# A selective-scan mixer and two feed-forward layers: a fifth state driven by TensorE, eleven by GpSimd, the chunk's order laid out anew, and two seams rearranged

**Profile.** How to read it: one execution, slowest core, us unless ns; L and a number is a source line. 1 busy time by engine, 2 the same in 40 slices (tenths; PEclk the granted TensorE clock), 3 DMA queues, 4 the chain that set the end, 5 groups by cost and what they waited for, 6 DMA issues and landing times. The chain is left out here.

```text
span 3740.8 us, 53922 instructions
## 1 busy us (share of the span) xinstructions
PE 3263.4 (87%) x15426; PEld 2203.4 (59%) x15426; DVE 3316.0 (89%) x3482; ACT 2724.1 (73%) x5202; POOL 2691.5 (72%) x2141
## 2 busy tenths in 40 slices
PE   5888889898988889798989888898779998889998
PEld 2555555555555556555555555555557776656776
DVE  3999998998999899999989998999976887976886
ACT  5887786787779678877977786788755654775653
POOL 3999998999899999989998998999931111561100
PEclk7999999999999999999999999999999999989999
DMA  3020211202020211202020211202020113641112
GB/s 138 10 96 18 97 61 47 89 18 90 19 96 20 96 52 55 90 18 89 19 97 18 97 50 57 89 18 80 34 94 18 69 53 127 228 185 51 69 36 85
DMA packets 83668, 259.01 MB, mean 69 GB/s; under 512 B 15212, under 2 KB 24044, under 8 KB 73092
## 3 DMA queue, kind: packets, MB, share of 16 engines
q1 hardware_dynamic: 82564, 254.04, 18.9%
q10 hardware_dynamic: 768, 1.05, 0.1%
HBM read 213.12 MB, written 41.95 MB: 68 GB/s over the span
## 5 line engine op out<-in xcount | busy, mean ns | idle before, releaser
L952 POOL TENSOR_TENSOR slot<-dtu,b_rep 128x512 f32<-128x512 f32 x1152 | 1450.5, 1276 | 100.7 <-PE ysum L451 100.0
L749 ACT ACTIVATE state<-dt,aneg 128x512 f32<-128x512 f32 x1152 | 786.4, 688 | 297.8 <-DVE slot L1061 253.9
L451 PE MATMUL ysum<-ident,slot 128*128 128x128 f32 x6144 | 839.7, 281 | 98.4 <-DVE slot L1061 66.0
L962 POOL TENSOR_TENSOR slot<-slot,c_rep 128x512 f32<-128x512 f32 x672 | 853.9, 1276 | 76.9 <-ACT carry L758 64.2
L451 PEld LDWEIGHTS ysum<-ident,slot 128*128 128x128 f32 x6144 | 717.1, 145 | 321.5 <-issue 172.6
L1061 DVE TENSOR_TENSOR slot<-state,c_rep 128x512 f32<-128x512 f32 x864 | 578.2, 671 | 0.0
L1053 DVE TENSOR_TENSOR_SCAN slot<-state,carry,slot 128x512 f32<-128x512 f32 x288 | 359.9, 1266 | 27.9 <-POOL slot L952 18.6
L1053 DVE TENSOR_TENSOR_SCAN slot<-state,slot 128x512 f32<-128x512 f32 x288 | 343.1, 1208 | 45.5 <-ACT state L749 43.3
L1053 DVE TENSOR_TENSOR_SCAN state<-state,carry,slot 128x512 f32<-128x512 f32 x288 | 363.6, 1275 | 0.7 <-issue 0.6
L1053 DVE TENSOR_TENSOR_SCAN state<-state,slot 128x512 f32<-128x512 f32 x288 | 347.2, 1216 | 1.9 <-ACT state L749 1.5
L569 PE MATMUL state<-diag_b,dtu_t 128*128 128x128 f32 x1536 | 224.1, 292 | 128.2 <-DVE slot L1061 71.2
(11 more groups left out here) (265 smaller groups left out, 6172.1 us busy)
## 6 DMA issues: line engine op xcount, KB each, us to landing
c_rep<-rows_of_b_and_c SPq DMA_DIRECT2D x64, 1024.0 KB, 4.9
xres_l<-between_layers SPq DMA_DIRECT2D x18, 1536.0 KB, 9.9
b_rep<-rows_of_b_and_c SPq DMA_DIRECT2D x32, 768.0 KB, 4.1
xn_l<-between_layers SPq DMA_DIRECT2D x13, 1536.0 KB, 7.1
b_rep<-rows_of_b_and_c SPq DMA_DIRECT2D x16, 1024.0 KB, 4.7
between_layers<-y SPq DMA_DIRECT2D x10, 1536.0 KB, 6.3
xn<-in_x SPq DMA_DIRECT2D x16, 768.0 KB, 4.5
xres<-in_x SPq DMA_DIRECT2D x16, 768.0 KB, 4.5
```

Source lines behind the costliest of these rows:

```text
L451: last = mm(ysum[:, cols], slot[:, (NS * k + n) % SLOTS, cols], ident[:], start=first and j == 0, stop=final, is_transpose=True, skip_grou ...
L749: af(state[:, (NS * k + n) % BANKS], dt[:, k], ACT.Exp, scale=aneg[:, k, n:n + 1]).then_inc(exp_done, 1)
L952: tt(slot[:, q % SLOTS], dtu[:, k % 2], b_rep[:, b_row(n)], ALU.mult).then_inc(dbu_done, 1)
L962: tt(slot[:, q % SLOTS], slot[:, q % SLOTS], c_rep[:, n], ALU.mult).then_inc(pool_mult_done, 1)
```

**Old kernel.**

| | before |
|---|---|
| median of 3 executions | 3740.67 us (3735.48 to 3741.78) |
| the profiled execution's own time | 3742.58 us |
| its span in the trace | 3740.8 us |
| mean granted TensorE clock | 0.954 |
| PE / DVE / ACT / POOL busy | 3263.4 / 3316.0 / 2724.1 / 2691.5 us |

**Computes.**

```
# layer 0, mixer: 768 inner channels, 16 states, 1024 steps an image
xz = xseq @ in_proj_w.T;  xin, z = split(xz)
u = silu(causal_conv3(xin) + conv_b)
dt, Bm, Cm = split(u @ x_proj_w.T);  dt = softplus(dt @ dt_proj_w.T + dt_proj_b)
A = -exp(A_log)
def step(h, (dt_t, B_t, C_t, u_t)):                 # h: channels x 16 states
    h = exp(dt_t[..., None] * A) * h + (dt_t * u_t)[..., None] * B_t[:, None, :]
    return h, einsum('bdn,bn->bd', h, C_t)
y = (ys + u * D) * silu(z);  x = x + y @ out_proj_w.T
# feed-forward, both layers: weights sign(W - mean) in 5 groups, groupwise absmax quantization
t = t + bitlinear(gelu(bitlinear(layernorm(t), W1, b1)), W2, b2)
# layer 1, convolution: 48 positions of 8 channels
x = x + depthwise_conv5x5(displace(layernorm_channels(x), round(offset)), gaussian(offset - round(offset)))
```

**Patch.**

`PE_N` gets state 14, driven by a diagonal of B like 7 and 15, so GpSimd drives eleven states and not twelve; `b_rep` loses a plane and `diag_b` gains one. The order in which the diagonals are set is now taken from `DIAG_AT` (`diag_order`). The constants that place the pieces of a chunk are set anew. At the end of the mixer the first mean is taken in the last step, the variances come before the last output projections, and only the first of the five signs of W1 is taken there: the other four are taken in the next block. The wait for the mixer's last store moves from the end of its block into the next one, to those that need it (`xres` and `y2` change places in SBUF for it). At the second seam the sum of a convolution image gets a buffer of its own (the place of `rstd`), and one transposition of the convolution (`turn_of_d`) is issued apart from its scaling.

```diff
@@ -27,30 +27,30 @@
 POOL_N, POOL_LAG = (0, 1, 2, 4, 7, 9, 10), 6
-PE_N, TURN_N, SCALE_AHEAD, SCALED = (7, 11, 13, 15), (11, 13), 6, 2
-SUM_AT = (5, 4, 5, 7, 8, 8, 10, 11, 12, 13, 14, 12, 12, 13, 15, 15)
-
-COPY_Y, TURN_Y_AT, GATED_Y_AT = 5, (29, 38, 56, 72, 80, 1), (33, 40, 59, 76, 83, 3)
+PE_N, TURN_N, SCALE_AHEAD, SCALED = (7, 11, 13, 14, 15), (11, 13), 6, 2
+SUM_AT = (6, 7, 7, 3, 8, 10, 10, 10, 12, 15, 15, 11, 14, 15, 15, 15)
+
+COPY_Y, TURN_Y_AT, GATED_Y_AT = 5, (27, 35, 51, 74, 81, 1), (32, 40, 55, 76, 84, 1)
 Y_IN = (BX, BZ, BY, BX, BX, BZ)
 OUT_AT, OUT_PER = (0, 1, 9), (3, 1, 1)
-OUT_IN, RES_AT = (BX, BY, BX), (11, 14, 20)
-LAST_OUT_IN, EARLY_OUT_AT, LATE_OUT_AT = (BX, BY, BZ), (86, 82, 84), (87, 88, 89)
+OUT_IN, RES_AT = (BX, BY, BX), (9, 16, 19)
+LAST_OUT_IN, EARLY_OUT_AT, LATE_OUT_AT = (BX, BY, BZ), (87, 82, 84), (88, 89, 90)
 X_SUM_AT = 86
-MEAN_AT, CENTER_AT, SQUARE_AT, VAR_AT, RSTD_AT, SCALE_AT = 16, 20, 26, 25, 31, 29
-GATE_AT, GATE_IN = (18, 20, 36, 45, 66, 70), (BX, BZ, BY, BX, BY, BZ)
-IN_AT, IN_IN = (28, 31, 32, 38, 43, 47), (BY, BZ, BX, BX, BY, BZ)
-CONV_IN_AT, CONV_AT = (36, 37, 39, 47, 50, 54), (34, 35, 38, 45, 49, 51)
-SILU_AT = (31, 41, 56, 79)
+MEAN_AT, CENTER_AT, SQUARE_AT, VAR_AT, RSTD_AT, SCALE_AT = 15, 22, 26, 23, 30, 28
+GATE_AT, GATE_IN = (20, 22, 35, 49, 64, 70), (BX, BZ, BY, BX, BY, BZ)
+IN_AT, IN_IN = (30, 32, 33, 35, 45, 47), (BY, BZ, BX, BX, BY, BZ)
+CONV_IN_AT, CONV_AT = (34, 37, 39, 48, 49, 53), (35, 36, 37, 49, 51, 52)
+SILU_AT = (31, 41, 56, 80)
 SILU_CONV, SILU_GATE = ((), (0, 1, 2), (3, 4, 5), ()), ((0, 1), (2,), (3,), (4, 5))
-XP_AT, XP_COPY_AT = 54, 59
-DT_AT, DT_IN = (56, 58, 63, 67, 4, 15), (BX, BY, BZ, BX, BZ, BZ)
-DT_READ_AT = (62, 65, 72, 74, 12, 24)
-DT_ADD_AT = (70, 72, 76, 93, 21, 30)
+XP_AT, XP_COPY_AT = 51, 59
+DT_AT, DT_IN = (56, 57, 63, 70, 2, 18), (BX, BY, BZ, BX, BZ, BZ)
+DT_READ_AT = (61, 63, 73, 77, 8, 23)
+DT_ADD_AT = (66, 75, 81, 95, 10, 40)
 EARLY = 4
 DT_U_AT = 4
-TURN_U_AT, COPY_U_AT = (87, 8, 28, 39, 58, 77), (95, 18, 33, 49, 67, 82)
-TURN_B_AT, COPY_B_AT = 82, 85
-DIAG_AT = (94, 4, 6, 7)
+TURN_U_AT, COPY_U_AT = (90, 9, 30, 39, 60, 75), (95, 18, 34, 47, 64, 85)
+TURN_B_AT, COPY_B_AT = 84, 92
+DIAG_AT = (94, 94, 0, 15, 5)
 HALO_AT = 20
@@ -80,6 +80,10 @@
     return [n for n in PE_N if n not in TURN_N]
+
+
+def diag_order():
+    return sorted(range(len(diag_n())), key=lambda i: ((DIAG_AT[PE_N.index(diag_n()[i])] + NS) % STEPS, i))
 
@@ -146,6 +150,7 @@
         acc = sb("acc", [P, 3, T])
+        xres = sb("xres", [P, CT, T])
         u.append(sb("u1", [P, KT, T]))
@@ -314,7 +318,6 @@
             store(B - 1, 1)
-            sp.wait_ge(x_stored, 16 * NCHUNK)
 
@@ -552,7 +555,7 @@
                     if q < NS:
-                        pe.wait_ge(diag_b_set, len(diag_n()) * c + diag_n().index(n) + 1)
+                        pe.wait_ge(diag_b_set, len(diag_n()) * c + diag_order().index(diag_n().index(n)) + 1)
                 if (q < BANKS) == (h == 1):
@@ -573,6 +576,8 @@
                 for q in range(STEPS):
+                    if not after and q == STEPS - 1:
+                        lead_mean(0)
                     for s in range(q - 2 * NS + 1, q + 1):
@@ -645,14 +650,14 @@
                     sum_state(NCHUNK - 1, KT - 1, n)
-            lead_mean(0)
             lead_mean(1)
             turn_y(NCHUNK - 1, 1, KT - 1)
             lead_var(0)
-            for m in range(CT):
-                out_proj(NCHUNK - 1, 1, m, (KT - 1,), LAST_OUT_IN)
             lead_var(1)
+            out_proj(NCHUNK - 1, 1, 0, (KT - 1,), LAST_OUT_IN)
+            out_proj(NCHUNK - 1, 1, 1, (KT - 1,), LAST_OUT_IN)
             lead_total()
+            out_proj(NCHUNK - 1, 1, 2, (KT - 1,), LAST_OUT_IN)
 
@@ -896,7 +901,7 @@
             copy_b(0, 0)
-            for i in range(len(diag_n())):
+            for i in diag_order():
                 set_diag(0, 0, i)
@@ -908,11 +913,10 @@
             lead_rstd(0)
+            lead_rstd(1)
             for m in range(CT):
                 residual(NCHUNK - 1, m, LAST_OUT_IN)
-            lead_rstd(1)
-            for q in range(GROUPS):
-                lead_sign(q)
+            lead_sign(0)
 
@@ -1128,11 +1132,13 @@
             gated_y(NCHUNK - 1, 1, KT - 1)
-            for q in range(GROUPS):
+            for q in range(3):
                 lead_sum(q)
             lead_scale(0)
+            lead_sum(3)
+            lead_sum(4)
+            lead_scale(1)
             lead_means()
-            lead_scale(1)
 
@@ -1173,8 +1179,8 @@
         TILE = HW * 4
-        places = [("w1", CT * HID * 4), ("xn", CT * TILE), ("w2", MT * DM * 4), ("hid", MT * TILE), ("sq", CT * TILE),
-                  ("rstd", TILE), ("xres", CT * TILE), ("y2", CT * TILE), ("shared", 17 * TILE)]
+        places = [("w1", CT * HID * 4), ("xn", CT * TILE), ("w2", MT * DM * 4), ("y2", CT * TILE), ("hid", MT * TILE), ("sq", CT * TILE),
+                  ("rstd", TILE), ("xres", CT * TILE), ("shared", 17 * TILE)]
         arena = ctx.enter_context(nc.sbuf_tensor("arena", [P, sum(n for _, n in places) // 4], F32))
@@ -1205,7 +1211,7 @@
         xsum = (put("xsum_0", [P, HW], "shared", 6 * TILE), put("xsum_1", [P, HW], "shared", 4 * TILE))
-        xsum_d = (xsum[0], put("xsum_d", [P, HW], "shared", 19 * TILE // 2))
+        xsum_d = [xsum[0], rstd] + [put("xsum_d", [P, HW], "shared", 19 * TILE // 2)] * (B - 1)
         gl = (put("gl_0", [P, AHEAD, HW], "shared", 7 * TILE, F32R), put("gl_1", [P, AHEAD, HW], "shared", 11 * TILE, F32R))
@@ -1316,6 +1322,8 @@
                     sp.wait_ge(stored, 16 * (MOVED[d] + 1))
+                if d < B and MOVED[d] == B - 1:
+                    sp.wait_ge(lead.x_stored, 16 * NCHUNK)
                 if d == B:
@@ -1494,7 +1502,7 @@
                         pe.wait_ge(means_done, GROUPS + 3)
-                    mm(ph[h][:], mean_w[:], xsum_d[d > 0][:, half(h)], start=True, stop=True).then_inc(mean_d, 1)
+                    mm(ph[h][:], mean_w[:], xsum_d[d][:, half(h)], start=True, stop=True).then_inc(mean_d, 1)
 
@@ -1623,7 +1631,9 @@
                     act.wait_ge(down_full, MT * (f + 1))
-                    if f == FIRST[1]:
+                    if f == 0:
+                        act.wait_ge(lead.x_stored, 16 * NCHUNK)
+                    elif f == FIRST[1]:
                         act.wait_ge(stored_d, 16 * B)
@@ -1738,8 +1748,14 @@
             take_high(0, 1)
+            sign1(0, 1)
             act.wait_ge(bias_in, 64)
             for m in range(MT):
+                if m == 1:
+                    sign1(0, 2)
+                if m == 2:
+                    sign1(0, 3)
+                    sign1(0, 4)
                 if m == 3:
@@ -1930,6 +1946,7 @@
                     blocks_rest()
+                    turn_of_d(0)
                 if more:
@@ -2008,6 +2025,8 @@
                                     ph[h][:].unsqueeze(1).broadcast_to([P, CT, T]), ALU.mult).then_inc(normed_d, 1)
+
+            def turn_of_d(d):
                 if d < B:
@@ -2061,6 +2080,7 @@
                 scale_of_d(d + 1)
+                turn_of_d(d + 1)
                 if d == TOTAL_IN:
@@ -2132,10 +2152,10 @@
                 elif d == 1:
-                    pool.wait_ge(down_full, DOWNS)
+                    pool.wait_ge(rstd_d, HALVES)
                 else:
                     pool.wait_ge(mean_d, HALVES * d)
-                o, a = xsum_d[d > 0], xd[d % 2]
+                o, a = xsum_d[d], xd[d % 2]
                 tt(o[:], a[:, 0], a[:, 1], ALU.add).then_inc(x_summed_d, 1)
                 pool.wait_ge(x_summed_d, 2 * d + 1)
                 tt(o[:], o[:], a[:, 2], ALU.add).then_inc(x_summed_d, 1)
```

More of the change, by code:

```diff
@@ L125, in __init__ @@
         self.x_first = [sem(f"x_first{h}") for h in range(HALVES)]
-        self.w2_in, self.x_summed = sem("w2_in"), sem("x_summed")
+        self.w2_in, self.x_summed, self.x_stored = sem("w2_in"), sem("x_summed"), sem("x_stored")
         self.mean_full, self.centered, self.squared, self.var_full = (
@@ L164, in mixer @@
         halo_bias = sb("halo_bias", [P, KT, 2])
-        xres = sb("xres", [P, CT, T])
         sq = xres
@@ L197, in mixer @@
         x_loaded = [sem("x_loaded0"), sem("x_loaded1")]
-        xres_loaded, x_stored = sem("xres_loaded"), sem("x_stored")
+        xres_loaded, x_stored = sem("xres_loaded"), lead.x_stored
         mean_full, centered, squared, var_full = sem("mean_full"), sem("centered"), sem("squared"), sem("var_full")
```

**After the run.** Change in run time: -0.44%.

The changed kernel takes 3723.36 us (median of 6, 3719.43 to 3727.99) against 3740.14 us of the kernel before (6, 3735.48 to 3745.16). The ratio is 0.9956, with a 95% interval from 0.9946 to 0.9966: 17 us faster, beyond the interval, where 54 us had been forecast. The two profiled executions differ by 18.8 us of span. The table divides that at two places: where the mixer's last product on VectorE ends, and where the first split (`xl`) of the next block starts.

The account below looks back on a forecast made before the run. VectorE was taken to bound the mixer, so only its idle time could be won: 3741 less 45 us in the mixer and 9 at the seams gives 3687 us, range 3625 to 3745.

Parts of the forecast that it names:

- the direction: Whole kernel: faster by over 0.2%, chance 0.78; within 0.2%, 0.08; slower, 0.14.
- the bound: First mixer, 300 to 2400 us: VectorE sets the end, its work unchanged; only 122 us idle there can be won.
- the seam: After the mixer, 2760 to 2770 us: moving VectorE's and TensorE's waits away is worth about 6 us.
- the signs and the norm: Seam after the mixer: VectorE and TensorE wait for these, part of the seam's 6 us.
- the last store: Seam after the mixer: VectorE and TensorE also wait for this store, part of the seam's 6 us.
- The second seam: Later seam: moving such waits away is worth about 3 us.
- GpSimd was to lose 122 us: Mixer: 96 multiplies of 1276 ns come off GpSimd, 122 us, about 95 of them in the stretch.
- the mixer's term: First mixer: a gain of 45 us out of some 155 us of VectorE's idle time.
- GpSimd's part of VectorE's idle time: Mixer: with slack on GpSimd, 17 us of VectorE's waits, plus perhaps the issue gaps, should go.
- the new order should more than absorb: Mixer chunks: sums, reads and projections, spread for five drives, outweigh TensorE's fuller load; no separate size given.
- The doubling of the waits for TensorE's drives: Mixer: TensorE comes late, VectorE's 60 us of waits double; about 3787 us; slower had chance 0.14.
- four matmuls a drive: Mixer: four more 128x128 matmuls per tile, each near 292 ns, put 112 us onto TensorE.

**Why the prediction was wrong.**

**The main cause of the measured outcome.** The change made the kernel 17 us faster: by the traces 10.4 us in the mixer, 5.9 at the seam behind it, the rest (2.5) within what the end of the kernel scatters by. The mixer runs 16 chunks of 168 us. It gave so little because most of VectorE's idle time stands at a chunk's head (the last quarter of the way from one centring of the input to the next, around the border of two chunks), where TensorE is full and works in order. In the other three quarters VectorE's idle time fell from 3.66 to 1.64 us a chunk, some 32 us over the mixer; at the head it grew from 5.66 to 7.04, some 22 us. The net is 0.6 us a chunk, 8 us in the fourteen chunks counted, and the mixer's two ends give the other 2. With nine of TensorE's products of a chunk's head left out (7.7 us a chunk) the changed kernel took 3686.94 us, 36 us less; with as many left out in the middle, 3736.04, 13 us more. That shows the head as what limits the changed kernel. That the fifth state itself fills the head is read from the traces alone: with the new order and four states the idle time, the loop's jumps set aside, was 2.6 us in the three quarters and the two parts' sum the same to 0.1 us (8.78 and 8.68 us a chunk).

**Right: the direction, the bound, the seam.** VectorE's work was to stay as it is, and did (3316.0 to 3316.2 us), so that only its idle time could be won. The seam after the mixer was put at 6 us; it was 5.9. Of what VectorE was said to wait for there, the signs and the norm were right (waits of 3.34 us for the sums of the signs, and of 1.61 and 1.00 for the norm, became one of 0.58); the wait where the last store had been named stayed, 3.36 us before and 2.95 after. The second seam was put at 3; no run shows it beyond scatter. GpSimd was to lose 122 us and lost 118.

**Wrong: the mixer's term.** The prediction took 45 us of the 155 us that VectorE was idle in the mixer; it measured 10. This is the step that failed, and three readings went into it. (A drive is the term dt·u·B that a scan adds, made by GpSimd for most states and by TensorE for the rest.)

First, "GpSimd's part of VectorE's idle time, 17 us, should go". The line of waits for GpSimd was four waits of 4.15 to 4.40 us, and beside it stood two for "issue" of 4.56 and 4.80 us: together 26.5 us, six waits about 337 us apart, one at each jump back of the mixer's loop over two chunks. The changed kernel has six as well, 26.5 us in sum, now put down to issue and to ScalarE; with the seams alone changed, and GpSimd's work as before, all six were put down to issue (30.7 us). GpSimd's name was on them by chance. With the fifth state given to TensorE in the old order, and the seams as changed, the kernel took 3740.33 us, against 3735.25 without that state: taking work off GpSimd paid nothing by itself, and its waits grew from 157 to 249.5 us in 2100.

Second, "the new order should more than absorb" TensorE's load. It did so outside the head and not at it. From 300 to 2400 us all of VectorE's waits for TensorE rose from 74.7 to 79.4 us, and what went were waits for ScalarE's decays, from 16.4 to 3.9 us (jumps left out), which the prediction did not name. The doubling of the waits for TensorE's drives, named as the way to a slower kernel, did not come either: 60.5 became 49.9. By time the new order needs the fifth state: with four states it took 3731.47 us, with five 3723.36. I had read VectorE's waits as a sum over 2100 us and not by their place in the chunk; TensorE had 21 us of idle time a chunk before, and none of it in the last two twelfths.

Third, TensorE's added load was put at four matmuls a drive, 112 us. Such a drive is eight instructions whose durations overlap; their group's busy time rose by 90 us (224.1 to 314.5), TensorE's by 51 in all. Some 12 of the 39 us between the two are the clock, which stood at half speed for 225 us of the mixer and not for 249; the rest is not settled. This error did not lift the forecast gain, but a sum over the whole mixer could not have told it anyway: what counted was how much of the load came at the head.

**A theory that fell on the way.** The gated product of a chunk's last tile, moved to step 1, shows 26.4 us of new waits. Put back to step 3 the kernel took 3724.78 us: the waits before it fell from 26.4 to 0.8 us, and those before the scans that take TensorE's drives rose by 24. That wait is where TensorE's lateness shows, not a cost of its own.

**What to carry to other kernels.**

Before pricing what an idle engine can win, place its waits within the period of the loop, and look at which other engine has no idle time in that place: a wait is worth having only where the full engine is relieved. Near-equal waits at the period of a loop point to the loop, whichever engine the profile names. And a wait that a one-line move takes away is not a gain until the next wait behind it has been looked at.

**What the runs showed of the hardware.**

**At each jump back of the loop VectorE idles.** The wait is 4.2 to 4.8 us before and 3.5 to 4.9 us after, at all six jumps. VectorE's timeline at such a place, before:

```profile
907.34 3.63 DVE L1053 TENSOR_TENSOR_SCAN slot<-state,carry,slot 128x512 f32<-128x512 f32 x3 [4.80 <-issue]
```

and after:

```profile
901.80 3.63 DVE L1057 TENSOR_TENSOR_SCAN slot<-state,carry,slot 128x512 f32<-128x512 f32 x3 [4.23 <-issue]
```

TensorE idles 3.16 us at the same place (issue), 3.2 to 4.5 us over the six, and the head behind it is worse: the gated product waits 2.2 to 3.8 us there, 1.08 to 1.26 us in the chunks without a jump. How VectorE's loss divides depends on the order of the work: with the new order and four states driven by TensorE it waited 2.2 to 2.9 us at the jump and 5.5 to 6.5 us before the gated product (1.7 without a jump). The Trainium skill, "Advanced Engine Details and Errata", section "Control Flow Timing", gives about 108 ns for a compare and branch; the waits here are some forty times that, so for this kernel the measured mean of 4.4 us decides. What fills them (instructions being fetched, or transfers: the 16 DMA engines are 60 to 100% busy in those microseconds) no run here tells apart, and a kernel without the loop was not tried.

**Less work on TensorE, lower clock.** With the cut in the middle the granted clock stood at its lower level (1.2 GHz, half) for 17.3 us a chunk, with the changed kernel for 11.5; 4.9 us of it lie in the second and third twelfths, where by their steps six of the nine products were cut, and where the changed kernel has none. TensorE's idle time in the second had gone from 1.24 to 3.33 us. TensorE's busy time a chunk fell by 4.9 us (period less idle, 150.3 to 145.4), not by the 7.7 cut: 5.8 us more at half speed are an estimated 2.9 us of longer matmuls. The Trainium skill, "TensorE: Matmul & The Clock Gate", section "What's actually happening", says that the clock is halved when the array has been idle and full when it has been busy; this trace agrees. That the slower matmuls are what made that kernel 13 us slower was not shown: VectorE's idle time grew by 0.87 us a chunk, 0.56 of it in the seventh twelfth, at steps where it waits for drives.
